# The first norm's scale is loaded before its shift, and the first block's K runs between the two

## The edit

The eight tiles that hold both vectors become sixteen of 0.5 MB, in six buffers: first the eight of the scale, then the eight of the shift. When the scale is summed, its columns are made (`colc`) and theta_K is scaled, from a copy `thKr` that lies in the tile that later holds W0 in bf16. Five of the first block's eight K tiles come next, then the sums and columns of the shift (`ms`, `cols`) and the bias, then the other three K tiles; the first block's K uses six PSUM banks that are free at that time instead of the two of the other blocks. ScalarE's eviction of K still waits for the bias. The first loads, all on SyncE's queue before but theta_K's, are now issued by three engines: the modulation by SyncE, x and the constants by ScalarE, and theta_K by GpSimd as its first instruction. GpSimd issues theta_V and W0 when the third tile of the shift is summed, where it was after ten of the sixteen sums. The core of the diff:

```diff
-    out += [("ln", 0), ("xn", 0), ("x", 0), ("mod", 0), ("ln", 1), ("xn", 1), ("x", 1), ("mod", 1),
-            ("ln", 2), ("xn", 2), ("x", 2), ("mod", 2), ("ln", 3), ("xn", 3), ("x", 3), ("mod", 3), ("cols",)]
-    out += [("k", 0, et) for et in range(DT)]
+    for g in range(4):
+        out += [("ln", g), ("xn", g), ("x", g), ("mc", g)]
+    out += [("mc", dt) for dt in range(4, DT)] + [("colc",)]
+
+    out += [("k", 0, et) for et in range(5)] + [("ms", dt) for dt in range(DT)] + [("cols",)]
+    out += [("k", 0, et) for et in range(5, DT)]
...
+        K0 = R + U
...
+            thKr = Wbf
             with ExitStack() as mctx:
-                wmb = mctx.enter_context(nc.sbuf_tensor("wmb", [P, 3 * 2 * D], F32))
+                wmb = mctx.enter_context(nc.sbuf_tensor("wmb", [P, MODS * D], F32))
...
+            def first_block_bank(et):
+
+                return K0[et % 6]
...
+                    elif kind == "colc":
+                        b = A[BANK[step, 0]]
+                        t.wait_ge(v_mod, DT)
+                        free_bank(t, step)
+                        for i in range(DT):
+                            m = t.matmul(b[:, i:i + 1], cb_bc[:, i * P:(i + 1) * P], ones_f[:, 0:1],
+                                         start=True, stop=True)
+                        m.then_inc(S["p_col"], 1)
                     elif kind == "cols":
                         b, b2 = A[BANK[step, 0]], A[BANK[step, 1]]
                         t.wait_ge(v_mod, 2 * DT)
                         free_bank(t, step)
-                        for i in range(2 * DT):
-                            a_ = mod_sums(0)[i // DT]
-                            m = t.matmul(b[:, i:i + 1], a_[:, (i % DT) * P:(i % DT + 1) * P], ones_f[:, 0:1],
+                        for i in range(DT):
+                            m = t.matmul(b[:, i:i + 1], sb_bc[:, i * P:(i + 1) * P], ones_f[:, 0:1],
                                          start=True, stop=True)
                         m.then_inc(S["p_col"], 1)
-                        t.wait_ge(ld_thK, 16)
-                        t.wait_ge(S["v_col"], 1)
+                        after(t, "v_col", *step)
                         free_bank(t, step, 1)
-                        for dt in range(DT):
-                            for et in range(DT):
-                                m = t.matmul(b2[:, et:et + 1], thK[:, dt * D + et * P:dt * D + (et + 1) * P],
-                                             sa_b[:, dt:dt + 1], start=(dt == 0 and et == 0),
-                                             stop=(dt == DT - 1 and et == DT - 1))
-                            m.then_inc(S["p_kc"], 1)
+                        for et in range(DT):
+                            for dt in range(DT):
+                                m = t.matmul(b2[:, et:et + 1], thKr[:, dt * D + et * P:dt * D + (et + 1) * P],
+                                             sa_b[:, dt:dt + 1], start=(dt == 0), stop=(dt == DT - 1))
+                        m.then_inc(S["p_kc"], 1)
...
+                        if kind == "k" and j == 0:
+                            b = first_block_bank(et)
+                            if et >= 6:
+                                after(t, "a_k", "k", 0, et - 6)
+                        else:
+                            b = A[BANK[step, 0]]
+                            free_bank(t, step)
...
-                    elif kind == "mod" or kind == "row":
-
-                        pair, tiles = (0, (2 * arg[0], 2 * arg[0] + 1)) if kind == "mod" else (1 + arg[0], arg[1:])
+                    elif kind == "mc" or kind == "ms":
+
+                        dt, a_ = arg[0], cb_bc if kind == "mc" else sb_bc
+                        n = dt if kind == "mc" else DT + dt
+                        if n == 0:
+                            v.wait_ge(a_c, 1)
+                        v.wait_ge(ld_wm[n % MODS], 16 * (n // MODS + 1))
+                        w = wmb[:, (n % MODS) * D:(n % MODS + 1) * D]
+                        if dt == 0:
+                            v.tensor_scalar_mul(a_[:, :], w, silc[:, 0:1]).then_inc(v_mod, 1)
+                        else:
+                            v.wait_ge(v_mod, n)
+                            v.scalar_tensor_tensor(a_[:, :], w, silc[:, dt:dt + 1], a_[:, :],
+                                                   op0=ALU.mult, op1=ALU.add).then_inc(v_mod, 1)
...
+                    elif kind == "colc":
+                        b = A[BANK[step, 0]]
+                        after(v, "p_col", *step)
+                        own_.then(v.tensor_scalar_add(cac[:, 0:DT], b[:, 0:DT], 1.0))
+                        v.tensor_scalar(cac[:, DT:2 * DT], b[:, 0:DT], -1.0, -1.0, op0=ALU.mult,
+                                        op1=ALU.add).then_inc(S["v_col"], 1)
+                        v.wait_ge(ld_thK, 16)
+                        own_.wait()
+                        for dt in range(DT):
+                            m = v.tensor_scalar_mul(thK[:, dt * D:(dt + 1) * D], thKr[:, dt * D:(dt + 1) * D],
+                                                    cac[:, dt:dt + 1])
+                        m.then_inc(S["v_thK"], 1)
                     elif kind == "cols":
                         b, b2 = A[BANK[step, 0]], A[BANK[step, 1]]
-                        v.wait_ge(S["p_col"], 1)
-                        v.tensor_copy(sa_b[:, :], b[:, 0:DT])
-                        v.tensor_scalar_add(cac[:, 0:DT], b[:, DT:2 * DT], 1.0)
-                        v.tensor_scalar(cac[:, DT:2 * DT], b[:, DT:2 * DT], -1.0, -1.0, op0=ALU.mult,
-                                        op1=ALU.add).then_inc(S["v_col"], 1)
-                        v.wait_ge(S["v_col"], 1)
-                        for dt in range(DT):
-                            v.wait_ge(S["p_kc"], dt + 1)
-                            m = v.tensor_scalar_mul(thK[:, dt * D:(dt + 1) * D], thK[:, dt * D:(dt + 1) * D],
-                                                    cac[:, dt:dt + 1])
-                        m.then_inc(S["v_thK"], 1)
+                        after(v, "p_col", *step)
+                        v.tensor_copy(sa_b[:, :], b[:, 0:DT]).then_inc(S["v_col"], 1)
+                        v.wait_ge(S["p_kc"], 1)
                         v.tensor_copy(kb[:, :], b2[:, 0:DT]).then_inc(S["v_kc"], 1)
...
-                g.wait_ge(v_mod, 2 * DT - 6)
+                g.wait_ge(v_mod, DT + 3)
...
-                    elif kind == "mod":
-                        for dt in (2 * arg[0] + 3, 2 * arg[0] + 4):
-                            if dt < DT:
-                                load_mod(sy, dt)
+                    elif kind == "mc":
+                        load_mod(sy, arg[0] + MODS)
+                    elif kind == "ms" and DT + arg[0] + MODS < 2 * DT:
+                        load_mod(sy, DT + arg[0] + MODS)
...
+            s_.dma_start(s_ident[:, :], d_ident[:, :]).then_inc(ld_const, 16)
+            s_.dma_start(xb[:, :], x_rows(0)).then_inc(ld_x[0], 16)
+            s_.dma_start(b_f32[:, :], d_b0[:, :]).then_inc(ld_b0, 16)
+            for g in range(1, 4):
+                t_, o = x_place(g)
+                s_.dma_start(t_[:, o:o + D], x_rows(g)).then_inc(ld_xp[g - 1], 16)
+            for dst, src in ((mtri, d_mtri), (s_mut1, d_mut1), (s_ebase, d_ebase), (s_slot, d_slot)):
+                s_.dma_start(dst[:, :], src[:, :]).then_inc(ld_const, 16)
             s_.wait_ge(ld_b0, 16)
             s_.wait_ge(g_set, 1)
             s_.copy(bb[0:1, :], b_f32[0:1, :]).then_inc(a_init, 1)
@@ -1833,40 +1879,35 @@
 
         def gpsimd_prog(g):
             flag_reg = g.alloc_register("beyond_pool")
+            w_cast(g, thKr, d_thK, ld_thK)
             for i, val in enumerate((EPS, 1.0, 0.0, -1.0)):
                 g.memset(cdb[:, i:i + 1], val)
             for one in (ones_f, ones_q):
                 g.memset(one[:, :], 1.0)
             g.memset(BX[:, 0:3 * P], 0.0)
             g.memset(bb[:, :], 0.0).then_inc(g_set, 1)
-            w_cast(g, thK, d_thK, ld_thK)
             role = role_of(g, "pool")
             with g.If_eq(role, 0):
                 PROGRAMS[0][3](g, Chain(g, g_own), flag_reg)
             with g.If_ne(role, 0):
                 PROGRAMS[1][3](g, Chain(g, g_own), flag_reg)
 
-        def load_mod(sy, dt):
-            if dt >= 3:
-                sy.wait_ge(v_mod, 2 * (dt - 2))
-            o = (dt % 3) * 2 * D
-            sy.dma_start(wmb[:, o:o + 2 * D],
-                         ap(d_wmod, dt * P * 6 * D, [[6 * D, P], [1, 2 * D]])).then_inc(ld_wm[dt % 3], 16)
+        def load_mod(sy, n):
```

More of the change, by code:

```diff
@@ L28 @@
 ZR = 4
+MODS = 6
 ACW = 640
@@ L217, in signals @@
         "bc": ["p_bc", "v_bc"], "vrow": ["p_vr", "p_vr", "a_vr", "a_vr", "v_thV"], "qcol": ["p_qc", "v_qc", "v_thQ"],
-        "cols": ["p_col", "v_col"] + DT * ["p_kc"] + ["v_kc", "v_thK"],
+        "colc": ["p_col", "v_col", "v_thK"], "cols": ["p_col", "v_col", "p_kc", "v_kc"],
     }.get(kind, [])
@@ L242, in place_banks @@
         kind = step[0]
+        if step[:2] == ("k", 0):
```

(50 more changed lines are left out.)

## The program it belongs to

```python
mod = (_silu(L0_c) @ L0_wmod).reshape(L0_c.shape[0], 6, 1, -1)
sa, ca, ga, sb, cb, gb = (mod[:, 0], mod[:, 1], mod[:, 2], mod[:, 3], mod[:, 4], mod[:, 5])
...
h = _layernorm(x, axis=-1) * (1 + ca) + sa
x = x + ga * _L0_attn_ref(h, theta_K, theta_V, theta_Q, W0, b0)
h = _layernorm(x, axis=-1) * (1 + cb) + sb
x = x + gb * _L0_ffn_ref(h, router_w, gate_w, up_w, down_w, shared_gate_w, shared_up_w, shared_down_w)
```

## The kernel as it stood

| what | us |
|---|---|
| median of three runs | 1615.85 |
| lowest and highest | 1603.39 and 1644.12 |
| the profiled execution, its own time | 1616.92 |
| its span on the slowest core (core 3) | 1615.3 |
| spans of the odd cores | 1612.0, 1615.3, 1609.5, 1596.2 |
| spans of the even cores | 1535.8, 1546.6, 1536.4, 1550.9 |
| TensorE busy on core 3 | 1417.2 (88%) |
| VectorE, ScalarE, GpSimd busy on core 3 | 738.8, 493.8, 304.0 |

### One profiled run, no edit

The page is one execution under the profiler, slowest core; times in us unless marked ns, Lnnn a source line. Parts: engine busy times, 40 slices in busy tenths (PEclk is TensorE's granted clock), DMA queues, the critical chain, the costliest instruction groups (busy, mean ns, idle before and its releaser), DMA issues.

```text
span 1615.3 us, 22747 instructions; the slowest of 8 cores (1535.8 to 1615.3 us)
## 1 busy us (share of the span) xinstructions
PE 1417.2 (88%) x7825; PEld 703.9 (44%) x7825; DVE 738.8 (46%) x1278; ACT 493.8 (31%) x784; POOL 304.0 (19%) x209
## 2 busy tenths in 40 slices
PE   0587899798968998999997899999797999989897
PEld 0343444344444444444543444644343444434354
DVE  2426555647444456457447423432122222222576
ACT  1144444345444444444434321122121111101010
POOL 0058875803300001001011110000000000000131
PEclk9999999899989999999998999999899999999999
DMA  9954356616457522122172659397999999974763
GB/s 238 265 114 136 105 151 125 156 53 169 85 131 137 157 66 92 53 92 76 43 170 92 169 126 239 105 221 146 213 194 210 170 202 224 180 157 173 272 209 131
DMA packets 82373, 244.16 MB, mean 151 GB/s; under 512 B 7365, under 2 KB 7493, under 8 KB 77638
## 3 DMA queue, kind: packets, MB, share of 16 engines
q0 software_dynamic: 47440, 112.75, 35.2%
q1 hardware_dynamic: 26870, 92.05, 17.2%
q10 hardware_dynamic: 7936, 37.75, 9.5%
HBM read 262.46 MB, written 78.64 MB: 211 GB/s over the span
## 4 chain that ended last, share of the span: by engine, by line
PE 71%; DMA 13%; DVE 8%; issue 5%; POOL 1%; ACT 1%; another core or an unknown queue 1%; SPq 0%; DVEq 0%; POOLq 0%; ACTq 0%
PE prep L664 9%; PE u L928 7%; PE gate L897 5%; PE u L826 5%; PE up L897 5%; PE up L894 5%; PE gate L894 5%; PE prep L928 4%; PE up L729 3%; PE up L756 3%; DMA w1u<-uw 3%; PE gate L729 3%; DMA w1u<-suw 3%; PE gate L746 2%; DMA wmb<-wmod 2%
## 5 line engine op out<-in xcount | busy, mean ns | idle before, releaser
L1416 DVE TENSOR_TENSOR act<-up,sgb 128x512 bf16<-128x512 f32 (+1 forms) x128 | 84.0, 658 | 317.1 <-PE up L897 194.6
L1084 ACT ACTIVATE sgb<-gate 128x512 bf16<-128x512 f32 (+1 forms) x128 | 73.0, 570 | 466.1 <-PE gate L897 228.2
L1292 DVE TENSOR_TENSOR WT<-WT,u 128x512 f32<-128x512 f32 x240 | 153.4, 679 | 52.3 <-PE u L826 52.0
L826 PE MATMUL u<-Gsb,Ktk 128*128 128x512 bf16 x480 | 129.7, 394 | 41.9 <-DVE WT L1292 40.8
L664 PE MATMUL prep<-hft,s_thK 128*128 128x512 bf16 x512 | 124.3, 391 | 7.5 <-ACT hft L993 3.4
L1054 ACT CAST Wbf<-WT 128x1024 bf16<-128x1024 f32 x120 | 124.7, 1041 | 14.7 <-DVE WT L1292 14.6
L1603 POOL DMA_INDIRECT hx<-h2m,sl x28 | 29.1, 1038 | 447.4 <-DVE sl L1399 441.8
L826 PEld LDWEIGHTS u<-Gsb,Ktk 128*128 128x128 bf16 x480 | 44.0, 100 | 99.5 <-issue 63.9
L1545 POOL TENSOR_SCALAR x2b<-x2b,silc 128x1024 f32<-128x1024 f32 x28 | 80.1, 2862 | 23.6 <-DMA x2b<-wmod 22.5
L664 PEld LDWEIGHTS prep<-hft,s_thK 128*128 128x128 bf16 x512 | 50.5, 100 | 72.2 <-issue 18.9
L746 PE MATMUL gate<-Wbf,Kft 128*128 128x512 bf16 x256 | 80.8, 391 | 0.0
(11 more groups left out here) (250 smaller groups left out, 2318.2 us busy)
## 6 DMA issues: line engine op xcount, KB each, us to landing
hx<-zero ACTq DMA_DIRECT2D x4, 5120.0 KB, 30.6
x2b<-wmod POOLq DMA_DIRECT2D x32, 512.0 KB, 5.1
yx<-ring SPq DMA_DIRECT2D x32, 512.0 KB, 5.9
xb<-x SPq DMA_DIRECT2D x22, 512.0 KB
wmb<-wmod SPq DMA_DIRECT2D x8, 1024.0 KB, 12.1
x2b<-x SPq DMA_DIRECT2D x16, 512.0 KB, 4.6
hx<-zero ACTq DMA_DIRECT2D x4, 2048.0 KB, 11.4
pair<-gw POOLq DMA_DIRECT2D x4, 2048.0 KB, 29.2
```

The lines of the kernel that those rows point to most:

```text
L826: m = t.matmul(U[jh][:, 0:512], Ktk[s % 2][:, cc * D + dt * P:cc * D + (dt + 1) * P], Gsb[:, cc * D + jh * 512:cc * D + (jh + 1) * 512], s ...
L1292: v.tensor_add(w, w, U[jh][:, 0:512]).then_inc(S["v_W"], 1)
L1416: v.tensor_mul(act[k % 2][:, fj * ACW:fj * ACW + COLS[k]], R[2 + n % 2][:, 0:COLS[k]], sgb[n % 2][:, 0:COLS[k]]).then_inc(v_act, 1)
```

## On the chip

The kernel now needs 0.76% less time.

| | before | after |
|---|---|---|
| median of 20 runs each, us | 1614.49 | 1602.11 |
| ratio of the times, 95% interval | 1 | 0.9924 (0.9902 to 0.9946) |
| the profiled execution, its own time, us | 1616.92 | 1603.37 |
| its span on the slowest core, us | 1615.3 (core 3) | 1601.8 (core 1) |

Of the 1615.85 us of before the ratio makes 12.3 us (8.7 to 15.8). Some executions in which one half of the chip ran slower are left out of the ratio; they are why single runs reach far above the medians.

What follows compares the result with a forecast made beforehand. Loads ahead of the first block's K were taken to bound the slow odd cores. K starting near 48 instead of 70 us and ending near 70 instead of 87 keeps 17 of 22 us: 1616 - 17 is about 1599 us, range 1582 to 1615.

Steps and rivals of the forecast that it cites:

- That the path ahead of K sets the end: Before the first block on the slow odd cores: a delay in the chain of waits costs its length at the end.
- That three queues cost some skew and gain nothing: First loads: the bytes ahead of K are here by about 35 us, with skew between queues 40.
- when the scale is there: Ahead of first block's K: about 8 MB arrive by about 35 us, 40 with skew; K starts near 48 instead of 70.
- the sum: First block's K: five tiles take 10.6 us, then shift's columns, bias and three tiles some 12; end near 70 us.
- The rates: Loads ahead of K: 164 GB/s for 20 us, then 310, as in the first stretches of the kernel before.
- The loads behind: After K: theta_V lands about when wanted, W0 has to come by 90 us; 17 of a possible 22 us kept.
- The rival: First loads: queues share engines, scale comes last, theta_V and W0 some 10 us later; about 1626 us, no separate chance given.

Runs made afterwards that it cites:

- the change and the one plain load: The change with one load, in an untaken branch for overfull experts, made plain instead of transposing; 0.9928 (0.9894 to 0.9962) of the kernel before.

## Looking back

### Why the prediction was right in direction and 5 us too large

**The main cause.** The kernel became 12.3 us faster (ratio 0.9924, 0.9902 to 0.9946) because K of the first block no longer waits for the shift: five of its eight tiles run while VectorE sums the shift. With only that undone, K behind the shift again and all the rest of the change left in, K started at 68.93 us instead of 53.03, and the kernel was 8 us slower than the change run beside it (medians 1613.5 and 1605.5 us). What was left of the gain, a ratio of 0.9977 (0.9944 to 1.0009), is not clear of its interval. The spread over three queues isn't needed: with x and the constants back on SyncE's queue the change had 0.9895 (0.9854 to 0.9937). One run stays unexplained: the kernel before with its first loads spread over three queues had 0.9952 (0.9916 to 0.9988), 7.8 us, although its first product with W0 came only 1.7 us earlier in the mean of the odd cores.

**That the path ahead of K sets the end: right.** The prediction held that a delay there costs its length at the end. On the four odd cores, which are the slow ones, the last K tile of the first block was evicted at 88.0, 88.1, 88.9 and 87.3 us before and at 75.3, 75.6, 73.1 and 75.8 us after, 13.1 us earlier in the mean, and the time fell by 12.3. Nothing of it was lost on the way that the interval would show.

**That three queues cost some skew and gain nothing: the skew was not seen.** The prediction let 5 us pass between the arrival of the bytes and that of the scale, as skew between the queues. With x and the constants back on SyncE's queue, K started at 53.77 us instead of 53.03 and the ratio was 0.9895 (0.9854 to 0.9937), so the number of queues is not what makes the scale late. In both kernels the DMA engines were full from 10 us on (busy share 1.00 to 1.06 in each stretch of 10 us up to 40). The Trainium skill says in "DMA: Bandwidth & Descriptors", under "Issuing engines are not separate DMA queues", that loads started by different engines end up on the same 16 DMA engines, so that several issuers save only the issuing time. The trace agrees, with the 0.7 us between the two starts of K.

**The term that was too small: when the scale is there.** The prediction counted 8 MB ahead of K (4 of scale, 2 of x, 2 of theta_K), took them to arrive by 35 us and the scale by 40 with skew between the queues, and so put K's start at 48 us. The scale's last sum started at 44.05 us and ended at 45.34, and K started at 53.03. From there on the sum held: K was to end at 70 us, 22 after its start, and its last tile was evicted at 75.61, 22.6 after. One part of that was luck: the prediction had a time for the landing of the shift's tiles but none for their sums, 10.5 us on VectorE, and these ended at 63.15 us, 0.9 us ahead of the fifth K tile (64.03). So the miss in the end, 17 us forecast and 12.3 measured, is the size of this one term, 5 us.

The rates were near: up to 40 us the core had moved 9.0 MB, and 9.5 MB before. The bytes were not, as the queues' lines of the kernel after show, up to 45 us on core 3 (queue, packets, MB, share of the 16 engines' time):

```profile
q1 hardware_dynamic: 2648, 5.89, 45.7%
q0 software_dynamic: 1040, 2.10, 29.7%
q10 hardware_dynamic: 1156, 2.38, 18.0%
```

The prediction's 8 MB are 8.4 as counted here, and the three queues carried 10.4 MB: 2.0 MB more came along, 0.3 of them constants on q10 and 1.7 on q1 beyond the scale's 4.2, which are tiles of the shift, issued from 29.2 us on, and x's next two tiles, issued at 32.2 and 32.6. At the 249 GB/s from 20 to 40 us these are 8 us by estimate, of which the 5 us for skew covered a part. No run held these bytes back by themselves.

theta_K, on q0, is loaded as f32 and written as bf16, and counts 2.1 MB; it took 29.7% of the engines' time, 14.1% for each MB, where q1 with the modulation took 45.7 / 5.89 = 7.8% and x on q10 7.6%. This price was in the prediction's rates already, since before theta_K came in the same 40 us (30.8% of the engines' time up to 45 us), so it doesn't explain the miss.

That it is the bytes on the engines and not the order of issue was tried both ways. With all eight tiles of the scale issued before 9 us the last sum started at 44.03 us, the same. With three tiles of x left out (1.57 MB) it started at 37.38 us, and K at 46.35 instead of 53.03.

**The loads behind: not binding, and not where the 5 us went.** theta_V was forecast to land about when it is wanted. It was issued at 56.8 us, 8.4 us later than before, because its issue waits for the third sum of the shift, and that stands behind theta_K's scaling on VectorE. It landed at about 75.4 us and was first used at 82.80. GpSimd's next issue, which waits for W0, came at 86.9 us, and W0's first use at 99.03. ScalarE, which turns W0 into bf16 ahead of that, began at 86.94 us without waiting for it on core 3 and waited 0.8 us for it on core 5. So the 5 us that the prediction took off for these loads (17 of a possible 22, which was K's forecast gain at its start) were not lost to them. They were lost between K's start and its end: on core 3 K started 17.4 us earlier and ended 12.5 earlier. Of the 4.9 us between, 4.0 went to the shift's columns and its product with theta_K, for which TensorE leaves K (64.03 to 67.99), and 0.9 to K's own matmuls (17.85 us against 16.95).

**The rival, that the scale comes last and W0 10 us late, with 1626 us,** needed the scale to come last, and so K to start no earlier than before. K started 17.4 us earlier. theta_V did land 5.9 us later (75.4 against 69.5), which cost nothing.

**The chances.** The change of 0.76% lies within 2%, to which the prediction gave 0.89, and the median of 1602.11 us lies in its range of 1582 to 1615 us, 3 us above the 1599 forecast.

### What to carry to other kernels

When a stage waits for two inputs of which one enters only at the eviction, as a bias does, load the other one first and run the stage's matmuls into free PSUM banks while the second input is loaded and summed; here 11 us of K went under 10.5 us of sums. Before a wait on loads, count all the bytes that move until it ends, also those of later stages that are issued meanwhile: here they were 2 of 10.4 MB. Spreading a full DMA phase over more issuing queues moved K's start by 0.7 us with the change and by 1.6 us without it, on core 3. A load that converted f32 to bf16 on the way took nearly twice the engines' time of a plain one for each MB written, as if counted by what it reads; no run separates that from the size of its packets (2 KB).

### What the runs showed that was not expected

The even cores lost the gain. The even cores of the kernel after (span, mean granted clock):

```profile
core 0: 1542.1 us, clock 0.957
...
core 2: 1545.6 us, clock 0.958
...
core 4: 1555.0 us, clock 0.956
...
core 6: 1543.7 us, clock 0.957
```

On the even cores K ended some 14 us earlier as well (73.2 us in the mean, 87.7 before), but their spans, 1546.6 us in the mean, are not shorter than before (1542.4). Their granted clock was 0.963 to 0.970 before and 0.956 to 0.958 after. Over more executions it is the same: in the series with the change and the one plain load, the even cores took 1550.2 us in the mean at 0.958 against 1550.1 before at 0.964, and the odd cores 1596.2 against 1608.0. Span times clock is about 1492 us before and 1480 after, so by this measure the work shrank by 12 us and the lower clock used it up. TensorE isn't busy all the time, so the product is a rough measure, and this is argued from it, not shown by a run. The kernel with K behind the shift had 0.962 to 0.966 on these cores, the queues alone 0.963 to 0.967, and the other four, which all have K between, 0.951 to 0.963. It cost nothing here because the odd cores set the time. What lowers the clock there was not tried.

A smaller loss: on core 3 the two first groups of V's matmuls took 2.44 and 3.33 us after and 1.89 and 1.73 before, at a granted clock of 0.66 from 90 to 100 us, a mean of its two levels (2.4 and 1.2 GHz), where it was 1.00 before from 100 to 110. This is 2.2 us of the 3.4 by which the gain at the first W0 product (9.1 us) is less than at K's end (12.5) on this core. TensorE had stood still ahead of V in both, while VectorE scaled theta_V, 3.7 us after and 3.1 before. But the change isn't what brings it: before, the first group took 3.4 to 3.5 us on cores 1, 5 and 7, at 0.83 from 100 to 110 us and behind the same 3.1 us, and after, core 5 had 1.89 us at 1.00. So on core 5 the gain at the W0 product is 17.0 us (110.50 to 93.45), more than at K's end (88.92 to 73.13).

The profile's clock is 1.00 for every stretch up to 60 us in the kernel after, yet K's first 16 matmuls took 5.82 us and the next 16 took 3.45. About a dozen of the first start 0.43 us apart and the others 0.22, a factor of two, as between the two levels; before, about fourteen start 0.43 us apart, at a recorded 1.00 as well. Early in the span the clock of the records is not borne out by the durations.
